# Set-up of a linear attention: keys spread by matmuls, third parts on GpSimd, weights turned inside the loop of the maxima

## The diff under test

Keys are no longer spread through DRAM, except the last 56 of each sequence: TensorE multiplies a row selector with them, and VectorE's one-hots read the result in PSUM. The small constants load first, the rest of them with the projection's loads. VectorE does four one-hots ahead of the factors. The third parts of items 2 to 6 move to GpSimd, ahead of and between its one-hots of the last tokens. TensorE gets matmuls on unused data at three places. The weights of the shift are turned in three passes of the loop of the maxima, and copied there, ahead of the negated maxima.

```diff
@@ loads
-            sp.dma_start(cf[:, :], A["const_f32"]).then_inc(loaded_frames, 16)
+            sp.dma_start(cf[:, 0:nearly], A["const_f32"][:, 0:nearly]).then_inc(loaded_frames, 16)
...
+            sp.dma_start(frame16, A["frame16"]).then_inc(loaded_ids, 16)
...
+            sp.dma_start(cf[:, nearly:cfn], A["const_f32"][:, nearly:cfn]).then_inc(loaded_proj, 16)
@@ GpSimd
-            nc.gpsimd.dma_start(dkey, xkey).then_inc(keys_in_dram, 16)
+            nc.gpsimd.dma_start(dkey, xkey[:, LAST0:L]).then_inc(keys_in_dram, 16)
             pool.wait_ge(keys_in_dram, 16)
-            for g in range(2):
-                b8 = slice(8 * g, 8 * g + 8)
-                nc.gpsimd.dma_start(keyb[:, b8], dkey[b8].rearrange("(a b) t -> a b t", a=1).broadcast_to([P, 8, L]))\
-                    .then_inc(keys_spread[g], 16)
+            nc.gpsimd.dma_start(keyl, dkey.rearrange("(a b) t -> a b t", a=1).broadcast_to([P, B, L - LAST0]))\
+                .then_inc(last_keys_spread, 16)
+            def third_part(n):
+                pool.wait_ge(part2_ready, n + 1)
+                nc.gpsimd.tensor_tensor(ITEMS[n][1][:, 2], rest(n), ITEMS[n][1][:, 1], ALU.subtract)\
+                    .then_inc(part3_ready, 1)
+            third_part(2)
+            third_part(3)
+            pool.wait_ge(last_keys_spread, 16)
+            for b in range(8):
+                last_onehot(b)
+            for n in range(4, 7):
+                third_part(n)
+            for b in range(8, B):
+                last_onehot(b)
@@ TensorE
+            def spread_key(b):
+                if b >= 2:
+                    pe.wait_ge(onehots_ready, b - 1)
+                mm(ps[:, 6 + b % 2, :], cbv("keysel")[:, b:b + 1].broadcast_to([B, P]), xkey, start=True, stop=True)\
+                    .then_inc(keys_spread, 1)
+            spin(5, 7, zeros[:, 0:P], zeros[:, 0:512])
...
+            spread_key(4)
+            spread_key(5)
+            spin(4, 3, zeros[:, 0:P], zeros[:, 0:512])
             pe.wait_ge(factors_centred, 2)
...
-            pe.wait_ge(part3_ready, 7)
+            pe.wait_ge(rest_ready, 7)
             for k, (i0, n) in enumerate(TILES4):
                 for i in range(n):
                     last = expand(ps[:, k, i * P:(i + 1) * P], i0 + i, HC, HC + D)
                 last.then_inc(h0_ready, 1)
+            spin(12, 5)
@@ TensorE, loop of the maxima
+                if i >= 13 and i < 16:
+                    if i == 13:
+                        pe.wait_ge(wsh_ready, 1)
+                        pe.wait_ge(scaled_sel_ready, 5)
+                    for a in range(8 * (i - 13), min(NB, 8 * (i - 12))):
+                        last = tp(bank16(i - 12)[0:KR, (a % 8) * P:(a % 8 + 1) * P], wsh[:, a], identb)
+                    last.then_inc(shift_turned, 1)
-            for i in range(NB):
-                last = tp(bank16(1 + i // 8)[0:KR, (i % 8) * P:(i % 8 + 1) * P], wsh[:, i], identb)
@@ ScalarE
-            A_(nm, ps[:, 0, :].bitcast(BF16)[0:KR, 0:HD], ACT.Copy).then_inc(shift_ready, 1)
-            act.wait_ge(shift_turned, 2)
             for k, n in enumerate((8, 8, 2)):
...
+            A_(nm, ps[:, 0, :].bitcast(BF16)[0:KR, 0:HD], ACT.Copy).then_inc(shift_ready, 1)
@@ VectorE
-            dve.wait_ge(keys_spread[0], 16)
-            for b in range(5):
-                onehots(b)
+            onehots(2)
+            onehots(3)
             dve.wait_ge(enc_ready, 2)
...
+            onehots(4)
+            remainder(0)
+            remainder(1)
+            for n in range(2):
+                dve.wait_ge(part2_ready, n + 1)
+                vec.tensor_tensor(ITEMS[n][1][:, 2], rest(n), ITEMS[n][1][:, 1], ALU.subtract)\
+                    .then_inc(part3_first, 1)
+            onehots(5)
+            for n in range(2, 7):
+                remainder(n)
+                for b in ((6,), (7, 8), (9,), (10, 11), (12,))[n - 2]:
+                    onehots(b)
+            for b in range(13, B):
+                onehots(b)
             dve.wait_ge(last_onehots, B)
```

More of the change, by code:

```diff
@@ L110, in constants @@
     cf = {
+        "ids": np.tile(np.arange(V), (P, 1)) * 1.0,
+        "pidx": p[:, None] * 1.0,
         "ident": eye,
         "centre": eye - 1.0 / D,
-        "frame16": np.tile(16.0 * (np.arange(L) * NT // L), (B, 1)),
         "sameexp": (p[:, None] % EH == p[None, :] % EH) * 1.0,
         "eyeexp": (p[:, None] == np.arange(EH)[None, :]) * 1.0,
-        "pidx": p[:, None] * 1.0,
         "lastid": (P + p[:, None] % V) * 1.0,
@@ L121, in constants @@
         "slot": np.stack([p, p + P], 1) * 1.0,
-        "ids": np.tile(np.arange(V), (P, 1)) * 1.0,
         "rowbase": V * ((P * np.arange(NTT)[None, :] + p[:, None]) * NT // L) * 1.0,
@@ L130, in constants @@
         "dftc": np.concatenate([lo, 0 * lo], 0),
+        "keysel": np.eye(B),
         "sel": np.stack([np.concatenate(
@@ L252, in program @@
         arC = sb("arC", [P, 4096 + 4 * H * (D + 1)])
-        keyb = at(arC, 0, B * L // 2, P, BF16).rearrange("p (b t) -> p b t", b=B)
+        keyl = at(arC, 0, B * (L - LAST0) // 2, P, BF16).rearrange("p (b t) -> p b t", b=B)
+        frame16 = at(arC, 4096, L, B)
         ring = at(arC, 4096, 4 * HD).rearrange("p (s c) -> p s c", s=4)
@@ L357, in program @@
         drows = dtab.rearrange("r q c -> (r q) c")
-        dkey = nc.dram_tensor("keys", (B, L), BF16, kind="Internal").ap()
+        dkey = nc.dram_tensor("keys", (B, L - LAST0), BF16, kind="Internal").ap()
         table = nc.dram_tensor("rows", (B * NT * V, TW), F32, kind="Internal").ap()
@@ L380, in program @@
         last_onehots = sem("last_onehots")
-        keys_spread = [sem(f"keys_spread{g}") for g in range(2)]
+        keys_spread, last_keys_spread, part3_first, wsh_ready = (
+            sem(n) for n in ("keys_spread", "last_keys_spread", "part3_first", "wsh_ready"))
         h0_ready, h0_var, s_ready, inv_s_ready, scales_turned = (
@@ L449, in _ @@
             sp.dma_start(xfrm[:, :], A["x_frames"]).then_inc(loaded_frames, 16)
-            sp.dma_start(cf[:, :], A["const_f32"]).then_inc(loaded_frames, 16)
-            ndft = 2 * P
+            nearly = V + 1
+            sp.dma_start(cf[:, 0:nearly], A["const_f32"][:, 0:nearly]).then_inc(loaded_frames, 16)
+            ndft = 2 * P + B
             sp.dma_start(cb[:, 0:ndft], A["const_bf16"][:, 0:ndft]).then_inc(loaded_dft, 16)
             sp.dma_start(xseq, A["x_seq"]).then_inc(loaded_ids, 16)
+            sp.dma_start(frame16, A["frame16"]).then_inc(loaded_ids, 16)
             sp.dma_start(wv, A["w_v"].rearrange("(j p) c -> p j c", p=P)).then_inc(loaded_w_vo, 16)
@@ L496, in read_slot @@
                 sp.dma_start(rb[KI:KS, j, QC:CW], drows[n * j:n * (j + 1), QC:CW]).then_inc(rb_slot_ready[j], 16)
-            sp.wait_ge(part3_ready, 2)
+            sp.wait_ge(part3_first, 2)
             write_tables(0)
             read_tables(0)
-            sp.wait_ge(part3_ready, 4)
+            sp.wait_ge(part3_ready, 2)
             write_tables(1)
-            sp.wait_ge(part3_ready, 5)
+            sp.wait_ge(part3_ready, 3)
             read_tables(1)
             write_tables(2)
-            sp.wait_ge(part3_ready, 7)
+            sp.wait_ge(part3_ready, 5)
             write_tables(3)
@@ L545, in _, with last_onehot @@
             pool.wait_ge(keys_ready, 1)
-            nc.gpsimd.dma_start(dkey, xkey).then_inc(keys_in_dram, 16)
+            nc.gpsimd.dma_start(dkey, xkey[:, LAST0:L]).then_inc(keys_in_dram, 16)
             pool.wait_ge(keys_in_dram, 16)
-            for g in range(2):
-                b8 = slice(8 * g, 8 * g + 8)
-                nc.gpsimd.dma_start(keyb[:, b8], dkey[b8].rearrange("(a b) t -> a b t", a=1).broadcast_to([P, 8, L]))\
-                    .then_inc(keys_spread[g], 16)
-            for b in range(B):
-                pool.wait_ge(keys_spread[b // 8], 16)
-                nc.gpsimd.tensor_scalar(ohl[:, b, LAST0 - 3 * P:P], keyb[:, b, LAST0:L], cfv("lastid"),
-                                        cfv("lastb")[:, b:b + 1], ALU.is_equal, ALU.mult).then_inc(last_onehots, 1)
+            nc.gpsimd.dma_start(keyl, dkey.rearrange("(a b) t -> a b t", a=1).broadcast_to([P, B, L - LAST0]))\
[4 more added lines that the diff above has]
+                    .then_inc(part3_ready, 1)
+            def last_onehot(b):
+                nc.gpsimd.tensor_scalar(ohl[:, b, LAST0 - 3 * P:P], keyl[:, b, :], cfv("lastid"),
+                                        cfv("lastb")[:, b:b + 1], ALU.is_equal, ALU.mult).then_inc(last_onehots, 1)
+            third_part(2)
+            third_part(3)
+            pool.wait_ge(last_keys_spread, 16)
+            pool.wait_ge(loaded_proj, 6 * 16)
+            for b in range(8):
[4 more added lines that the diff above has]
+                last_onehot(b)
             nc.gpsimd.memset(base, 0).then_inc(search_consts, 1)
@@ L559, in _ @@
             nc.gpsimd.memset(onesf, 1.0).then_inc(search_consts, 1)
-            pool.wait_ge(shift_ready, 2)
```

(114 more changed lines are left out.)

## The computation

```python
h = tok(x)                                    # 16 x 512 x 128
a = layer_norm(_layernorm(h), norm_gamma)
q, k, v = split(einsum('bnc,fc->bnf', a, w_qkv), 3)   # 8 heads of 64
q = softmax(q, axis=-1) * scale
k = softmax(k, axis=-2)                       # over the tokens
context = einsum('bhnd,bhne->bhde', k, v)
out = einsum('bhde,bhnd->bhne', context, q)
h = h + layer_norm(einsum('bnf,cf->bnc', out, w_out), out_gamma)
h = h + experts(_layernorm(h))                # 32 experts choose 256 tokens each
```

## The kernel as it stood

| what | us |
|---|---|
| time, median of 3 runs | 460.81 (460.57 to 460.87) |
| the profiled execution: its own time, its span | 457.83, 456.0 |
| set-up: start to the first projection of the attention's loop | 0 to 73.1 |
| keys written to DRAM (the chain's DMA) | 8.55 to 15.86 |
| keys spread to all partitions (the chain's DMA) | 16.16 to 20.91 |
| loop of the maxima on VectorE (lines 1296 and 1300) | 55.9 to 66.85 |
| 18 turns of weights after it (line 711) | 68.03 to 70.16 |

### Its profile

One profiled execution on the slowest core, in us unless ns is written; L12 is line 12 of the kernel. 1 busy time (PEld: TensorE's weight loads), 2 busy tenths in 40 slices (PEclk: granted clock), 3 DMA queues, 4 the chain that ended last, 5 costly groups with the idle time before them and its releaser, 6 DMA issues.

```text
span 456.0 us, 7352 instructions
## 1 busy us (share of the span) xinstructions
PE 320.8 (70%) x2614; PEld 236.6 (52%) x2614; DVE 276.5 (61%) x955; ACT 161.1 (35%) x315; POOL 234.1 (51%) x220
## 2 busy tenths in 40 slices
PE   4361377999999887778868767788756756658610
PEld 3311343677877763455537656675545544546510
DVE  4369994898888588968786987767531222221010
ACT  4032106855655458512224322333322222223300
POOL 3260001865555240000037888878888788888752
PEclk9966556999999997999898888799997889897865
DMA  7705798310000040356222333333333333333321
GB/s 242 255 1 120 241 256 230 85 25 3 1 1 2 1 124 1 103 140 167 60 57 43 49 50 41 45 47 51 41 46 48 51 37 47 47 51 44 42 22 17
DMA packets 39522, 33.48 MB, mean 73 GB/s; under 512 B 7521, under 2 KB 34455, under 8 KB 39231
## 3 DMA queue, kind: packets, MB, share of 16 engines
q1 hardware_dynamic: 26879, 21.46, 17.5%
q0 software_dynamic: 12608, 11.56, 16.0%
HBM read 21.04 MB, written 11.97 MB: 72 GB/s over the span
## 4 chain that ended last, share of the span: by engine, by line
PE 34%; DVE 26%; POOL 12%; DMA 11%; issue 8%; ACT 5%; SPq 3%; POOLq 0%; DVEq 0%; ACTq 0%
POOL out_dram L622 8%; DVE arB L1448 6%; DMA arC<-rows,rowi 5%; PE ps L967 5%; PE ps L977 4%; PE ps L729 4%; PE ps L740 4%; POOL arC L608 4%; PE ps L677 3%; PE ps L730 3%; SPq L529 3%; DVE oh L1203 2%; DVE mx L1296 2%; PE ps L779 2%; PE ps L796 2%
## 5 line engine op out<-in xcount | busy, mean ns | idle before, releaser
L622 POOL DMA_INDIRECT out_dram<-arC,toki x64 | 103.6, 1619 | 28.6 <-issue 14.8
L1563 DVE TENSOR_SCALAR arC<-ps,arC 128x128 f32<-128x128 f32 x64 | 19.5, 346 | 94.6 <-PE ps L977 94.6
L608 POOL DMA_INDIRECT arC<-rows,rowi x64 | 64.2, 1003 | 23.5 <-issue 18.9
L967 PE MATMUL ps<-arC,arA 128*128 128x256 f32 (+1 forms) x192 | 64.7, 476 | 15.5 <-ACT arC L1158 15.5
L1166 ACT ACTIVATE arC<-ps,bup 128x256 f32<-128x256 f32 (+1 forms) x96 | 42.9, 472 | 47.0 <-PE ps L967 46.8
L977 PEld LDWEIGHTS ps<-arA,arC 128*128 128x128 f32 (+1 forms) x384 | 56.7, 221 | 5.2 <-issue 2.5
L977 PE MATMUL ps<-arA,arC 128*128 128x128 f32 (+1 forms) x384 | 55.7, 302 | 0.8 <-DVE arC L1563 0.8
L967 PEld LDWEIGHTS ps<-arC,arA 128*128 128x128 f32 (+1 forms) x192 | 36.9, 211 | 29.6 <-ACT arC L1158 23.2
L1158 ACT ACTIVATE arC<-ps 128x256 f32<-128x256 f32 x32 | 12.3, 383 | 86.7 <-PE ps L954 84.0
L1448 DVE SCALAR_TENSOR_TENSOR arB<-arB,cand 128x288 bf16<-128x288 f32 x84 | 39.2, 517 | 1.0
L954 PE MATMUL ps<-cf,arC 128*128 128x128 f32 x64 | 14.3, 307 | 32.8 <-DMA arC<-rows,rowi 32.8
(11 more groups left out here) (253 smaller groups left out, 677.5 us busy)
## 6 DMA issues: line engine op xcount, KB each, us to landing
out_dram<-arC SPq DMA_DIRECT2D x16, 256.0 KB, 2.6
arC<-keys POOLq DMA_DIRECT2D x2, 1024.0 KB, 5.8
arA<-in_w_up SPq DMA_DIRECT2D x1, 1364.0 KB
arA<-in_w_down SPq DMA_DIRECT2D x1, 1360.0 KB
arA<-factors SPq DMA_DIRECT2D x6, 216.0 KB
rows<-arB SPq DMA_DIRECT2D x1, 1024.0 KB
arC<-rows,rowi POOLq DMA_INDIRECT x64, 2.6
out_dram<-arC,toki POOLq DMA_INDIRECT x64
```

Source lines behind the costliest of these rows:

```text
L608: pool.indirect_dma_start(xg[:, e % 4, h, :], None, table, bass.IndirectOffsetOnAxis(ap=rowi[:, 2 * e + h:2 * e + h + 1], axis=0))\
L622: pool.indirect_dma_start(out, bass.IndirectOffsetOnAxis(ap=toki[:, 2 * n + h:2 * n + h + 1], axis=0), eo[:, n % 4, h, :], None, compute_o ...
L967: mm(ps[0:n, 1 + k, 0:CAP], wup[:, e // GS, k * P:k * P + n], xgT[:, e % 2, :], start=True, stop=True).then_inc(up_ready, 1)
```

## Forecast, written ahead of the run

Up to the loop of the maxima the kernel was taken as one chain, mostly VectorE's, with everything later hanging on it. Sum: 460.8 - 5.4 (count) - 3.5 (weights turned earlier) + 0.5 (loop delayed) = 452.4 us, range 450.0 to 455.5.

## On the chip

Change in run time: -1.1%.

The changed kernel takes 455.48 us (median of 4, 455.24 to 457.66) against 460.84 us before (460.57 to 461.23): ratio 0.9888, 95% interval 0.9863 to 0.9913, so 5.4 us faster by the medians and 1.1% by the ratio. The forecast was 452.4 us, 8.4 faster. In a second comparison the same two kernels took 458.77 and 461.32 us (10 and 15 executions), ratio 0.9918 (0.9882 to 0.9953). The gain is certain, its size within some microseconds, and it is smaller than forecast in both.

What follows compares the result with a forecast made beforehand.

Steps and rivals of the forecast that it cites:

- The factors follow the encoding directly: Set-up: keys now come from matmuls, so the factors no longer wait for DRAM; encoding's end put at 17.2 us.
- The next term: Set-up: the second part of item 2 begins 7 us after the factors, where it took 8.8 before.
- GpSimd becomes the queue that sets the count: Set-up: five third parts and sixteen one-hots, 13.9 us in line; count starts at 38.6 instead of 43.98, gaining 5.4.
- the factors' 7 us: Set-up: the 7 us that the factors gain, of which the count was to gain only 5.4.
- The 24.5: Set-up: the time in us near which the third parts were to start on GpSimd.
- The turns in the loop: Loop of the maxima: weights turned earlier save 3.5 us at its end; 2.13 us of turns cost 0.5 back.
- Everything later hangs on that chain: Up to the loop of the maxima: one chain, mostly VectorE's, on which everything later depends; no separate size.

Runs made afterwards that it cites:

- the set-up's part: The changed kernel with the turns of the weights and their copies put back behind the loop of the maxima: 458.47 us, ratio 0.9947 to the kernel before.
- two loads moved: The changed kernel with the early constants and the frame table loaded from GpSimd's queue instead of SyncE's: 454.86 us, ratio 0.9851 to the kernel before.

## Review

### Why the set-up came out as forecast and the end did not

The change makes the kernel 5.4 us faster (460.84 to 455.48) because the set-up reaches the attention 8.17 us earlier: 5.2 us because the factors no longer wait for keys spread through DRAM, 3.0 us because the weights are turned while the loop of the maxima runs. It is not 8 us faster because the stretch in which the table of rows and the token rows are written out gives 2.6 us back: of the lead of 8.17 us, 5.54 are left at the experts' first gather. The forecast was 452.4, a gain of 8.4.

**The factors follow the encoding directly: right.** The forecast put the encoding's end at 17.2 us; it came at 17.11, and VectorE took its sums up at 17.15 instead of 24.27. The keys' way over DRAM, 8.55 to 20.91 us before, was what had held VectorE. The next term was too large: the forecast gave 7 us from the factors to the second bf16 part of the third of the seven items (its item 2), 8.8 before, and it took 5.6 (17.15 to 22.72). TensorE's granted clock was 1.00 from 17 to 27 us there; before, it was 0.53 from 21 to 27.

**GpSimd becomes the queue that sets the count: right, and in its size partly by luck.** Forecast: third parts and last one-hots, 13.9 us of work from 24.5 on, let the count start at 38.6 and not at once with the factors' 7 us. (The 24.5 is a slip: its terms, 17.2, 7 and 0.6, add up to 24.8.) It started at 38.78, after VectorE had stood 5.89 us for GpSimd's last one-hot. Two errors cancelled: GpSimd began at 23.43, 1.1 us early, and its queue lasted 15.2 us, to 38.65, instead of 14.1, as its subtraction takes 1.15 us instead of 1.04, with 1.1 us of waiting between the first two. The same subtraction took VectorE 0.67 us, so the move costs GpSimd 1.7 times the time. The Trainium skill, GPSIMD Engine Reference, section 4.1, puts elementwise work with two inputs at about twice VectorE's time on GpSimd; the trace agrees in kind, with 1.15 against 0.67 us. The gain of this part is 5.2 us, forecast 5.4; run alone, the set-up's part took 458.47 us against 461.72.

**The turns in the loop: right.** Forecast: 3.5 us gained as the turned weights' copies no longer end last, and 0.5 back as the turns delay the loop. From the count's start to the attention's first maximum it is 29.57 us before (73.55 - 43.98) and 26.60 after (65.38 - 38.78): 3.0. The loop itself, from its first reduction to the last tile's, grew from 55.87 to 66.85 into 50.67 to 62.28, by 0.6. Run alone, this part took 458.14 us against 461.72.

**"Everything later hangs on that chain": here the forecast failed.** It carried its 8.4 us to the end of the kernel in one line, and the sum had no term for anything behind the set-up. The lead lasts for another 110 us of attention and router, and 8.17 us are still there at 174.89. But the writes of token rows stand on SyncE's queue behind the eighteen writes of the table, and the sixth copy of token rows waits for the first of them to land. In the kernel before it landed 2.38 us after its issue, in the changed kernel 4.71, though it was issued 9.0 us earlier. TensorE stood 3.15 us instead of 1.63, came back at the lower of its two levels (granted clock 0.50, 1.2 GHz; twelve matmuls of 128 columns in 1.46 us against 0.84), and VectorE waited 4.67 us for its sums instead of 1.62. At the experts' first gather 5.54 of 8.17 us were left.

That pace of the matmuls is what the Trainium skill states in TensorE: Matmul & The Clock Gate, section "Wait — 56ns, not 53.3ns?": 106.7 ns from one 128-column matmul to the next at 1.2 GHz and 55.6 at 2.4. The trace agrees: 1.46 - 0.84 = 0.62 us over twelve is 52 ns more for each.

Two runs tie the loss to those writes. With GpSimd issuing them, VectorE waits 0.42 us instead of 4.16, the time from the attention's first maximum to the experts' first gather falls from 163.64 to 160.55 us, and the changed kernel takes 455.04 us where, beside it, it took 458.77 without that edit. With the same edit in both, the old and the new set-up are 460.27 and 453.09 us, 7.2 apart, near the 7.5 by which the attention starts earlier in them.

**What stays open.** Why the first write lands later in the new set-up isn't settled. It did in all four executions of changed kernels whose SyncE writes the token rows (3.90 to 4.71 us, against 2.38 to 2.67 in three with the old set-up), and in the changed kernel's trace the sixteen DMA engines all but stand still for a microsecond while one issue of SyncE takes 2.24 us. That the queue had carried two more loads was tried both ways and isn't it: without them it still took 4.50 us, and with two spare ones the kernel before still took 2.67. These are consecutive microseconds, the first of them one microsecond after the first issue, windows view of the changed kernel:

```profile
191.76:192.76 1.00, 0.88 (x5) 0.20 (x2) 1.00 (x5) 0.00 (x0) 0.00 (x0) 1.00 1.09 308
192.76:193.76 1.00, 0.39 (x2) 0.30 (x2) 0.54 (x6) 0.00 (x0) 0.00 (x0) 1.00 0.68 202
193.76:194.76 1.00, 0.00 (x0) 0.00 (x0) 0.96 (x4) 0.00 (x0) 0.00 (x0) 1.00 0.07 12
194.76:195.76 1.00, 0.00 (x0) 0.00 (x0) 0.69 (x5) 0.00 (x0) 0.00 (x0) 1.00 1.01 304
```

The DMA share goes 1.09, 0.68, 0.07, 1.01; in the kernel before it stays at 1.02 through the same microseconds. Nor does a late landing by itself cost the 2.6 us: with the set-up's part alone the first write landed after 3.90 us, TensorE paused 2.33 us, kept its clock, and the stretch from the attention to the experts took 161.4 us, where the kernel before took 161.1. What the long stretches share is the fall of the clock, and it isn't the new set-up's alone: the kernel before with two spare loads had it too after a pause of 2.49 us, waited 3.84 us and took 163.2. So a part of the 2.6 us is the luck of the profiled pair.

The experts' stretch, from its first gather to the end, is open too. It took 221.3, 223.3 and 224.1 us in three traces with the old set-up and 222.9 to 227.0, in the mean 225.0, in six with the new one. These overlap, and no run here was made to tell whether a part of the lead goes there; with the set-up's part alone, where the stretch of the writes lost next to nothing, it took 226.4 us, and a lead of 5.9 us brought 3.3. The profiled execution of the kernel before had the shortest, at 457.83 us against a median of 460.84. The two spans, 456.0 and 453.6, therefore understate the gain of the medians.

**The range.** The forecast's 450.0 to 455.5 us had room for the set-up's terms and none for what lies behind them; 455.48 is at its very edge. The kernel before itself took 458.1 to 464.2 us in 24 of 25 executions, and the second comparison put the changed kernel at 458.77, outside.

### What to carry to other kernels

A lead is worth what is left of it at the last place where something else can end a wait: follow it from stage to stage in the trace before it is carried into the time, and look above all at writes that one engine issues in line and at rings of buffers that are freed by DMA. A DMA that frees a buffer should not stand behind unrelated writes on the same queue if another engine is idle; here the cure took one loop's move and brought the changed kernel from 458.77 to 455.04 us (in the kernel before, where VectorE waited 1.62 us and not 4.16, its 1.5 us lay inside the noise). When work moves to a slower engine, sum what that engine does in line up to the next point where all meet: that sum, not the gain of the engine that was freed, was the result of the set-up.

### What the runs showed of the hardware

- Behind a pause of TensorE of 1.63 us (kernel before) and of 2.33 us (the set-up's part alone) its granted clock stayed at 1.00. Around pauses of 2.49 (kernel before, two spare loads), 2.68 (changed, two loads moved), 2.82 and 3.15 us (changed, two executions) in the same place it fell to 0.50. The next twelve matmuls then took 1.09 to 1.46 us instead of 0.84, except behind the pause of 2.68: there they took 0.84 still, the clock fell about 1 us later, and the twelve of the next round took 1.44.
- The third issue of the 256 KB writes on SyncE took 1.60 to 2.29 us in four traces with the new set-up and 0.56 in three with the old one; in the changed kernel the two on either side of it took 0.38 and 0.50, and the DMA share fell to 0.07 in one microsecond of it.
- Twelve matmuls on unused data behind the first expansion of rows didn't hold the clock for what they precede: in the changed kernel TensorE then stands 8.52 us, until 46.14, and the clock is 0.50 when its next matmuls turn the scales, as the windows view has it.

```profile
36.00:46.00 10.00, 1.62 (x8) 0.53 (x6) 6.80 (x44) 0.22 (x1) 2.85 (x9) 0.83 0.77 250
46.00:51.00 5.00, 3.78 (x31) 3.32 (x31) 4.86 (x15) 1.76 (x3) 0.00 (x0) 0.50 0.98 269
```
